# Cross attention's loads and value blocks one stage ahead, time mixing's weights scaled under it

### Which function is being tuned?

```python
# cross attention: q from layernorm(x), k and v from 64 latent rows of width 64
q, kv = ln(x) @ Wq.T, latent @ Wkv_expand.T          # 16 heads of 16
x = x + softmax_causal(q @ k.T / 4) @ v @ Wout.T
# time mixing (x has its inner layernorm; sx is x one token back)
xk = sx + mix_k * (x - sx)                            # and xv, xr
r = sigmoid(xr @ Wr.T); k = xk @ Wk.T; v = xv @ Wv.T
def step(carry, kv):                                  # over 64 tokens
    num, den, norm = carry
    kt, vt = kv
    ct = curr_w + kt
    cn = jnp.maximum(ct, norm)
    e_prev, e_cur = jnp.exp(norm - cn), jnp.exp(ct - cn)
    out = (e_prev * num + e_cur * vt) / (e_prev * den + e_cur)
    dpn = decay + norm
    new_norm = jnp.maximum(dpn, kt)
    e_d, e_k = jnp.exp(dpn - new_norm), jnp.exp(kt - new_norm)
    return (e_d * num + e_k * vt, e_d * den + e_k, new_norm), out
x = residual + (r * wkv) @ Wo.T
```

### Which lines change?

Cross attention's loads move into the first experts' block, behind the combine rows of weight tile 2. The value buffer comes ready from memory (2.2 MB) with them instead of from GpSimd. Time mixing's loads move to cross attention's block, and its GpSimd work on weights and decay with them; the decay's exponential is done in cross attention. In both attentions loads are awaited singly and some keys and evictions are ordered anew; self attention's first queries have a PSUM bank of their own. In time mixing the first keys are projected ahead of the second transposes, ScalarE does logarithms, exponentials and sigmoids in pairs of units, and VectorE's order follows it.

```diff
@@ head_attention @@
+        KEYS_OUT = [[(s_ka, 1), (s_kd, 1)], [(s_ka, 2), (s_kd, 2)]] if shared else [
+            [(s_ka, 1), (s_ka, 2)], [(s_ka, 3), (s_kd, 1)]]
+        def query_bank(blk, c):
+            return psS[1][c] if shared and blk == 0 else psP[c]
-                if not shared:
-                    pool.memset(vblk[:, :, :, :], 0.0).then_inc(s_vz, 1)
...
-                if not shared:
+                if later is not None:
                     pool.wait_ge(s_c2, 1)
-                    for k in range(2):
-                        last = pool.memset(vblk[64 * k:64 * k + 64, :, :, 2 * DH + k:2 * DH + k + 1], 1.0)
-                    last.then_inc(s_z, 1)
+                    later.constants(pool)
...
                     for c in range(HC):
-                        pe.wait_ge(s_kd if c else s_ka, blk + 1)
-                        product(psP[c], wq, qin, c, blk, s_qp)
+                        if blk or not shared:
+                            pe.wait_ge(*KEYS_OUT[blk][c])
+                        product(query_bank(blk, c), wq, qin, c, blk, s_qp)
...
-                for n in ("wk", "wq", "wv", "wo") if shared else ("lat", "wk", "wv"):
-                    pe.wait_ge(s_w[n], 16)
                 if shared:
                     turned(0)
+                    pe.wait_ge(s_w["wk"], 16)
                     pe.wait_ge(s_xa, HC)
                     keys(0)
                 else:
+                    for n in ("lat", "wk", "wv", "wq", "wo"):
+                        pe.wait_ge(s_w[n], 16)
                     keys(0)
-                    for g in range(EARLY):
+                    for g in range(2):
                         latent_values(g)
-                    for n in ("wq", "wo"):
-                        pe.wait_ge(s_w[n], 16)
                     turned(0)
+                    for g in range(2, EARLY):
+                        latent_values(g)
                 turned(1)
+                pe.wait_ge(s_w["wq"], 16)
...
@@ experts, SyncE @@
                 weights(2)
+                if more is not None:
+                    more(sp)
                 for j in range(4, NT):
                     load(j)
                     weights(j - 1)
@@ time mixing, GpSimd's part, now in cross attention's block @@
+    def constants(self, pool):
+        ...
+        for m in range(3):
+            pool.wait_ge(self.s_w[m], 16)
+            for back in range(2):
+                for ic in range(HC):
+                    pool.tensor_scalar(self.wm[m][back][:, ic, :], self.w[m][:, ic, :], self.mixer[:, m, back, ic:ic + 1],
+                                       None, ALU.mult).then_inc(self.s_scaled, 1)
+        pool.wait_ge(self.s_pd, 1)
+        ...
+        link(pool.tensor_copy(dec[:, :, :], shift[:, 1, :].unsqueeze(2).broadcast_to([P, HC, BLK])))
@@ time_mix, TensorE @@
                 turned(0)
-                turned(1)
-                pe.wait_ge(s_mixed, 4)
                 pe.wait_ge(s_pad, 1)
                 pe.wait_ge(s_xa, 2)
                 for c in range(HC):
                     project(0, 0, c, kr[0][c], s_k)
+                turned(1)
+                project(1, 0, 0, vs[0][0], s_v)
...
@@ time_mix, ScalarE @@
                 roots(1)
-                act.activation(shift[:, 0, :], cols["time_decay"][:, :], ACT.Exp).then_inc(s_pd, 1)
+                both_weights(0)
                 token_rows(1, 0)
-                act.wait_ge(s_dec, 1)
-                both_weights(0)
                 both_weights(1)
-                inverse(0)
+                both_weights(2)
+                inverses((0, 1))
+                both_weights(3)
                 receptance(0)
                 receptance(1)
-                inverse(1)
-                both_weights(2)
-                both_weights(3)
-                inverse(2)
+                inverses((2, 3))
                 receptance(2)
                 receptance(3)
-                inverse(3)
@@ time_mix, VectorE @@
+                denominators(0)
+                numerators(0)
+                maxima(2)
+                denominators(1)
+                numerators(1)
+                maxima(3)
+                denominators(2)
+                quotients(0)
+                quotients(1)
+                numerators(2)
+                denominators(3)
+                numerators(3)
+                received(0)
+                received(1)
+                quotients(2)
+                quotients(3)
+                dve.wait_ge(s_grow, TILES)
                 for n in range(2):
-                    denominators(n)
-                    numerators(n)
-                    if n == 1:
-                        maxima(2)
-                    quotients(n)
...
+                    residual(n + 1, 2 * n, 2, vs[0][n])
+                received(2)
+                received(3)
```

More of the change, by code:

```diff
@@ L788, in _, with head_attention @@
                     dve.tensor_tensor(X[:, t, :], X[:, t, :], psO[t % 2][:, 0:HID], ALU.add).then_inc(s_x, 1)
-def head_attention(nc, sems, name, X, ident, w, s_w, mask_value, latent, loads):
+def head_attention(nc, sems, name, X, ident, w, s_w, mask_value, latent, loads, vblk=None, s_vblk=None, later=None):
     shared = latent is None
@@ L843, in head_attention @@
         s_a, s_ae, s_b, s_be, s_o, s_oe, s_f, s_fe = (sem(n) for n in ("a", "ae", "b", "be", "o", "oe", "f", "fe"))
-        s_D2, s_vd, s_vz = sem("D2"), sem("vd"), sem("vz")
+        s_D2, s_vd = sem("D2"), sem("vd")
+        KEYS_OUT = [[(s_ka, 1), (s_kd, 1)], [(s_ka, 2), (s_kd, 2)]] if shared else [
+            [(s_ka, 1), (s_ka, 2)], [(s_ka, 3), (s_kd, 1)]]
         NV = BATCH // 2
@@ L941, in keys @@
                             pe.wait_ge(s_q, c + 1)
+                            pe.wait_ge(*KEYS_OUT[0][c])
                         product(psP[c], wk, kin, c, blk, s_k)
@@ L1032, in scores @@
                 def scores(T):
-                    pe.wait_ge(s_ka, T // 4 + 1)
-                    pe.wait_ge(s_kd, T // 4 + 1)
+                    for c in range(HC):
+                        pe.wait_ge(*KEYS_OUT[T // 4][c])
                     pe.wait_ge(s_q, HC * (T // 4) + HC)
@@ L1072, in _ @@
                 pe.wait_ge(s_c2, 1)
-                pe.wait_ge(s_z, 1 if shared else 2)
+                pe.wait_ge(s_z, 1)
                 scores(0)
@@ L1079, in _ @@
                 queries(1)
+                for n in ("wv", "wo"):
+                    pe.wait_ge(s_w[n], 16)
                 if not shared:
@@ L1111, in token_rows, with masked_keys @@
                     act.activation(qin[:, c, tokens(half)], psT[c][:, :], ACT.Copy).then_inc(s_xa, 1)
[L1113 to L1119, removed]
+                def masked_keys(blk, c):
+                    act.wait_ge(s_k, HC * blk + c + 1)
+                    act.wait_ge(s_hm, 1)
+                    for a in range(HPR):
+                        dst, bank = head_keys(blk, c, a)
                         last = act.activation(dst, bank, ACT.Copy, scale=headmask[:, a:a + 1])
-                    if a1 == HPR:
-                        last.then_inc(s_ka, 1)
+                    last.then_inc(s_ka, 1)
                 def query_rows(blk):
@@ L1127, in query_rows @@
                         act.wait_ge(s_qp, HC * blk + c + 1)
-                        act.activation(qT[:, c, tokens(blk)], psP[c][:, :], ACT.Copy).then_inc(s_q, 1)
+                        act.activation(qT[:, c, tokens(blk)], query_bank(blk, c)[:, :], ACT.Copy).then_inc(s_q, 1)
                 def exps(T):
@@ L1141, in _ @@
                 if not shared:
[L1142 to L1149, removed]
+                    masked_keys(0, 0)
+                    masked_keys(0, 1)
+                    root(1)
+                    for c in range(HC):
+                        token_rows(0, c)
+                else:
+                    for c in range(HC):
+                        token_rows(0, c)
+                    root(1)
+                    masked_keys(0, 0)
                 token_rows(1, 0)
                 query_rows(0)
-                even_keys(1, 0, HPR)
+                masked_keys(1, 0)
                 exps(0)
@@ L1187, in _ @@
                                            ACT.Copy).then_inc(s_ae, 1)
+                    if step == 1 and later is not None:
+                        later.decay(act)
             @block.vector
@@ L1231, in value_rows @@
                 def value_rows(g, halves):
-                    dve.wait_ge(s_z, 2)
+                    dve.wait_ge(s_vblk, 16)
                     dve.wait_ge(s_vp, g + 1)
@@ L1308, in _ @@
                 if shared:
+                    odd_keys(0)
                     last_rows()
-                odd_keys(0)
-                if not shared:
+                else:
                     for g in range(2):
@@ L1340, in _, with experts @@
                         blocks(step - 2)
-def experts(nc, sems, name, X, ident, stream, router, cdram, E, K, NT, gated, out=None, s_out=None):
```

(157 more changed lines are left out.)

10 lines of the change are left out of this document (removed).

### What did one profiled run look like?

One profiled execution on the slowest core, in us unless ns is written; L12 is line 12 of the kernel. 1 busy time (PEld: TensorE's weight loads), 2 busy tenths in 40 slices (PEclk: granted clock), 3 DMA queues, 4 the chain that ended last, 5 costly groups with the idle time before them and its releaser, 6 DMA issues. The chain is left out here.

```text
span 1469.9 us, 21536 instructions
## 1 busy us (share of the span) xinstructions
PE 1340.5 (91%) x7304; PEld 986.6 (67%) x7304; DVE 843.4 (57%) x1670; ACT 722.1 (49%) x1332; POOL 885.7 (60%) x582
## 2 busy tenths in 40 slices
PE   6699999999999999977868999997959699999998
PEld 5477777776777777646335788884544368888886
DVE  4677777776777777723665333336667863333333
ACT  0467777676677776620424333332536443333332
POOL 1189999999999999970362555553031145555553
PEclk8799999999999999988988899997979799999999
DMA  9000000000000000000001443420000124343341
GB/s 294 25 1 24 23 23 24 23 23 25 23 24 23 24 23 24 0 1 29 1 4 42 126 125 101 125 79 26 1 30 0 45 68 112 104 114 111 106 119 58
DMA packets 48463, 79.19 MB, mean 54 GB/s; under 512 B 3868, under 2 KB 31788, under 8 KB 47952
## 3 DMA queue, kind: packets, MB, share of 16 engines
q1 hardware_dynamic: 48368, 77.98, 18.5%
HBM read 76.58 MB, written 1.38 MB: 53 GB/s over the span
## 5 line engine op out<-in xcount | busy, mean ns | idle before, releaser
L710 DVE TENSOR_REDUCE la_nm<-la_psS 128x1 f32<-128x400 f32 (+1 forms) x512 | 287.6, 573 | 65.6 <-PE la_psS L464 40.7
L541 POOL TENSOR_TENSOR la_PS<-la_PS,la_PT 128x1024 f32<-128x1024 f32 x128 | 303.4, 2370 | 14.5 <-ACT la_PT L649 0.5
L649 ACT ACTIVATE la_PT<-la_psE 128x512 f32<-128x512 f32 x384 | 228.0, 599 | 157.3 <-PE la_psE L488 142.1
L1483 POOL TENSOR_TENSOR f_hlo<-f_h,f_hhi 128x512 fp32r<-128x512 f32 x116 | 150.3, 1297 | 235.2 <-ACT f_hhi L1669 235.2
L1817 DVE TENSOR_TENSOR f_t<-f_psU,f_cw 128x512 f32<-128x512 f32 x104 | 71.9, 692 | 281.0 <-PE f_psU L1543 281.0
L1669 ACT ACTIVATE f_hhi<-f_h 128x512 fp32r<-128x512 f32 x116 | 73.3, 632 | 257.9 <-DVE f_h L1821 239.8
L464 PE MATMUL la_psS<-la_KThi,la_Q 128*128 128x400 f32 (+1 forms) x512 | 178.2, 371 | 8.5 <-DVE la_Q L701 6.5
L500 PE MATMUL la_psV<-la_PT,KV 128*64 128x256 f32 x1536 | 184.5, 383 | 0.0
L487 PE MATMUL la_psE<-la_Q,la_KThi 128*128 128x512 f32 (+1 forms) x416 | 168.4, 405 | 2.3 <-issue 2.3
L488 PE MATMUL la_psE<-la_Qm,la_KTlo 128*128 128x512 f32 (+1 forms) x416 | 165.2, 397 | 0.0
L500 PEld LDWEIGHTS la_psV<-la_PT,KV 128*64 128x64 f32 x1536 | 104.9, 137 | 62.5 <-issue 16.0
(11 more groups left out here) (372 smaller groups left out, 2505.2 us busy)
## 6 DMA issues: line engine op xcount, KB each, us to landing
f_Wraw<-in_f_stream SPq DMA_DIRECT2D x58, 384.0 KB, 4.5
f_cw<-f_combine SPq DMA_DIRECT2D x86, 256.0 KB, 4.0
raw<-in_ctx SPq DMA_DIRECT2D x16, 768.0 KB
lw_wq<-in_wq SPq DMA_DIRECT2D x1, 2048.0 KB, 19.1
lw_wo<-in_woT SPq DMA_DIRECT2D x1, 2048.0 KB, 23.3
f_cw<-f_combine SPq DMA_DIRECT2D x4, 448.0 KB, 3.7
lw_wkcq<-in_wkcqT SPq DMA_DIRECT2D x1, 1536.0 KB, 13.7
f_cw<-f_combine SPq DMA_DIRECT2D x4, 384.0 KB, 3.8
```

Source lines behind the costliest of these rows:

```text
L541: pool.tensor_tensor(s[:, 1:3, :], s[:, 1:3, :] if n else t[:, 0:2, :], t[:, 2 + 2 * n:4 + 2 * n, :], ALU.add).then_inc(s_add, 1)
L649: act.activation(weights_of(qt, kt), psE[kt % 3][0:rows(kt), :], ACT.Exp).then_inc(s_ex, 1)
L710: dve.tensor_reduce(nm[:, k, c:c + 1], psS[c % 2][:, 0:min(b, KEYS) - a], AX.X, ALU.max).then_inc(s_mx, 1)
L1483: pool.tensor_tensor(hlo[blk][:, :], h[blk][:, :], hhi[blk][:, :].bitcast(F32), ALU.subtract).then_inc(s_hlo, 1)
```

### How long did it take before?

| | us |
|---|---|
| median of 3 runs (1471.55 to 1474.70) | 1473.92 |
| profiled execution: its own time | 1471.91 |
| its span | 1469.9 |
| PE busy, share of the span | 1340.5 (91%) |
| DVE busy | 843.4 (57%) |
| ACT busy | 722.1 (49%) |
| POOL busy | 885.7 (60%) |
| self attention begins / experts / cross attention / time mixing / last experts | 687.5 / 769.7 / 1007.4 / 1085.7 / 1163.3 |

### Did it help?

New time over old: 0.9914, so faster.

The changed kernel takes 1459.80 us (median of 5 runs, 1457.39 to 1462.06) against 1473.76 us (5 runs, 1468.54 to 1474.70). The ratio is 0.9914, with a 95% interval from 0.9893 to 0.9936: faster by 0.64% to 1.07%.

The account below looks back on a forecast made before the run. No single engine bounds the touched stretches: each is an unoverlapped relay between TensorE, VectorE and ScalarE. Gains of 4.5 + 2.5 + 8 less 1.5 make 13.5 us off 1473.9, so 1460 us, range 1452 to 1467.

Parts of the forecast that it names:

- Time mixing, forecast 8 us: Time mixing stage: its end comes about 8 us earlier, by walking the three queues with the profile's durations.
- the first scan waits for projections that stand behind transposes of tokens not yet normalised: Time mixing's start: projections queued behind second-half transposes hold the first scan until 1106.3; the change puts it near 1100.5.
- VectorE afterwards sets the pace: Time mixing after the first scan: VectorE is the pace-setter; before, it waits 5.5 us for inverses and 4.8 for keys.
- fewer exchanges of ScalarE's function tables: Time mixing, ScalarE: ten table loads cut to about eight, counted within the stage's 8 us.
- scaled weights and the new place of the transposes together: Time mixing's start: scaled weights and transposes behind the projections put the first scan near 1100.5 instead of 1106.3.
- Cross attention, forecast 4.5 us less 0.5: Cross attention's start: scores some 4.5 us earlier through loads ahead and ready value blocks; 0.5 us lost to GpSimd's scaling.
- TensorE, running at the lower clock, would be the bound: Cross attention's start: with clock 0.50, TensorE's queue limits the gain to 4.5 us, not the 9 VectorE alone would allow.
- The 0.5 us set down for GpSimd's scaling beside the stage: Cross attention's start: GpSimd's scaling of time mixing's weights now runs beside it, 0.5 us lost.
- Self attention, forecast 2.5 us: Self attention: loads awaited singly and a free bank for its queries give some 2.5 us.
- First experts, forecast 1 us lost: First experts: early loads delay tile 4, whose rounding on ScalarE stands before an eviction; 1 us lost allowed.
- The queue of some 10 us: First experts: 3.1 MB of early loads ahead of tile 4 and combine rows, some 10 us at 289 GB/s.

### Why was the prediction right?

The prediction was 1460 us (1452 to 1467); the kernel took 1459.8, against 1473.8 before. The main cause of the gain is the order of work in the three queues of time mixing (TensorE, ScalarE, VectorE). With the orders put back and all else of the change kept, the kernel took 1470.5 us, and time mixing 78.5 us instead of 69.6. The rest of the change alone is not faster than before by an amount clear of noise (ratio 0.999, 0.9976 to 1.0004).

**Time mixing, forecast 8 us, measured 8.0.** The prediction saw two things. First, the first scan waits for projections that stand behind transposes of tokens not yet normalised. That holds and is the largest single part: with only the second transposes put back ahead of the first projections the stage took 74.8 us, 5.3 more, and VectorE waited 6.2 us at its first scan instead of 1.8. The forecast had the first scan about 5.8 us earlier; it came 5.2 us earlier within the stage. Second, VectorE afterwards sets the pace, once it no longer waits 5.5 us for inverses. It held too: the wait for inverses is gone from the trace, and the rest of the orders is worth 3.6 us. That these 3.6 us are that wait was not shown by a run of its own.

One reason beside it was wrong. The prediction counted fewer exchanges of ScalarE's function tables, ten loads cut to about eight, as part of the gain. The stage had twelve table loads of 1.28 us before, not ten, and has eight after. With logarithm and exponential of each unit done one after the other, which adds four loads again, the kernel took 1458.8 us and the stage 69.9. ScalarE had the time for them: VectorE was at other units' work. The Trainium skill, "ScalarE: Activation LUTs", section "What ACT_TABLE_LOAD costs", gives about 1283 ns for a load and about 1380 ns of drain beside it. The first agrees with the trace, the second doesn't show: in that kernel 1.32 us lie between the end of a logarithm (1120.68) and the start of the exponential (1122.00), load included. The section "Table sets: the hidden batching unit" holds one load enough for a logarithm followed by an exponential; here there is one between every such two.

The part that the change's description names, weights scaled a stage ahead, gave nothing. With loads and scaling back in time mixing's own block and the new orders kept, the kernel took 1460.4 us and the stage 69.4: the scaled key weights are ready at 7.0 us into the stage, and the tokens that they meet at 10.0. With the orders of before, scaling ahead did not help either (78.5 us against 77.6). The prediction named scaled weights and the new place of the transposes together as what brings the first scan forward, and gave them no separate prices; the second did it.

**Cross attention, forecast 4.5 us less 0.5, measured 4.6.** Before, TensorE stood 7.2 us for a load and VectorE's variance took 3.03 us beside a memset. The prediction expected that TensorE, running at the lower clock, would be the bound and hide VectorE's part. The granted clock was 0.50 for 16 us from the stage's start with TensorE busy 15.73 of them. With the memset back in the stage the variance took 3.03 us again and the first scores still started 19.9 us into the stage (20.0 as changed). So 2.2 MB of ready value blocks brought no time that can be seen. By the trace the loads ahead made the gain: TensorE started its keys 0.3 us into the stage instead of 5.0, and then took as long to the first scores (19.7 us, 19.6 before), which came 4.6 us earlier. No run put these loads back alone. The 0.5 us set down for GpSimd's scaling beside the stage is borne out by nothing: with the scaling taken out the stage was 1.1 us shorter, but no wait of TensorE went with it, and the difference lies in four matmuls that ran, for the most part, before the clock fell (2.44 us instead of 3.75).

**Self attention, forecast 2.5 us, measured 2.0.** It was read from the two traces only. The first scores start 19.3 us into the stage instead of 21.6: TensorE's first transposes start 1.3 us earlier in it, no longer waiting 7.20 us for the last load, and a wait of 1.70 us for the keys' eviction amid the queries is gone. The stage has the same length, 80.0 to 80.3 us, in all seven traces of kernels with the change.

**First experts, forecast 1 us lost: the term that was mis-sized.** The mechanism was foreseen: 3.1 MB of early loads in one burst ahead of weight tile 4 and of the combine rows in one queue. The queue of some 10 us was about right (a weight tile landed 13.6 us after its issue, where the median is 4.5). What was too small is what the wait costs: the 1 us was set down for ScalarE's rounding of tile 4 alone, while VectorE also waited 9.0 us for the combine rows of tile 3. In the traces of before and after the stage lost 3.7 us. Over all traces the mean is 240.3 us with the burst and 238.0 without, a loss of 2.2 us, with single kernels from 0.2 to 4.2 us above that 238.0. With the same bytes issued one piece per weight tile the stage took 238.2 us and the kernel 1457.7. The Trainium skill, "DMA: Bandwidth & Descriptors", section "Queues, rings and completion order", has descriptors consumed in ring order on each DMA engine; the late landing behind the burst, and its absence when the burst is spread, agree with it.

The sum forecast was 13.5 us; the medians differ by 14.0, the traces of before and after by 10.6. The last experts, which no kernel changed, scatter by 2.3 us, and what the burst costs by 4.0. Added up, the stages as measured give 8.0 + 4.6 + 2.0 - 2.2 = 12.4 us. The three gains were sized well, each within 0.5 us; that the total comes within 0.5 us of the forecast is luck, for the loss in the first experts was more than twice the size set down, and the scatter filled the gap.

### What carries over to other kernels?

When a stage is a relay between engines, look in each queue for work that stands ahead of what the next engine waits for and itself waits for something later: moving one group of transposes behind the first projections was worth 5.3 us here, with no instruction saved. Work moved out of a stage, or table loads saved, count only if they were what ended a wait; GpSimd's scaling, its memset and four of ScalarE's table loads all had slack in the changed kernel. That nobody waits for an early load doesn't make it free: it can delay transfers behind it in the queue that somebody waits for. Issued in pieces between those, it delayed none here.

### What did the runs show of the hardware?

Beside a 3.7 us memset on GpSimd, a VectorE instruction on 128x4 elements took 3.03 us, against 0.65 us without the memset, beside GpSimd's smaller work, and 0.17 us with GpSimd idle. It ended as the memset did (1012.29 and 1012.26 us in the kernel before, 1010.26 and 1010.24 in the one with the memset put back), as if it had stood until then. Undoing it gave nothing here.

At the start of cross attention TensorE had nothing to do for about 2.6 us, and then was busy 15.7 of the first 16 us, with 64-row and 128x128 matmuls in fp32. The granted clock of these 16 us was 0.50 to 0.57 in all seven kernels with the change, that is, nearly all of them ran at the lower level (1.2 GHz). When it fell differed between kernels with the same instructions up to there: before the stage began in the changed kernel, within the first 2 us of it (0.90) in the one with the scaling taken out, which made 1.1 us. The last eight matmuls of cross attention took 2.2 us at 1.00 in one kernel and 3.8 us in another, where the clock had fallen to 0.50. What decides it could not be told from these runs.
